# The second bias of the finished rows added by VectorE between its squares, in place of GpSimd

## What was changed

`finish` is gone from GpSimd. `add_bias2` on VectorE adds the second bias in four pieces of 128x512: one before `hidden(b, 7)`, one before `hidden(b, 8)`, two before `hidden(b, 9)` (all four before `hidden(b, 7)` in the last block). ScalarE's relu of the finished rows moves from two places, before `hidden(b, 2)` and before `hidden(b, 3)`, to one behind `hidden(b, 6)`. The transposes of those rows move from before `hidden(b, 6)` and `hidden(b, 10)` to before `hidden(b, 10)` and `hidden(b, 11)`. `finished` counts pieces, so that the store of a block's rows waits for four of them. GpSimd's in-order program keeps `residual(b)` inside `gather(R * b + 3)`.

```diff
@@ SyncE
-                        sp.wait_ge(finished, b + 1)
+                        sp.wait_ge(finished, J * (b + 1))
                         sp.dma_start(mid_blocks[b], res[:, :, :]).then_inc(stored, 16)
                         sp.wait_ge(stored, 16 * (b + 1))
...
+                    sp.wait_ge(rows1[R - 1].gathered, 16)
                     load_turned1(1, 1)
                     load1(1, 1)
-                    sp.wait_ge(finished, NB)
+                    sp.wait_ge(last_biased, len(TAIL))
@@ GpSimd
-                    def finish(b):
-                        pool.wait_ge(outs.ready, J * (b + 2) if b is not NB - 1 else J * NB + len(TAIL))
-                        pool.wait_ge(biases_copied, 2)
-                        pool.tensor_tensor(res[:, :, :], res[:, :, :],
-                                           bias2[:, :].unsqueeze(1).to_broadcast([P, J, D]), ALU.add).then_inc(finished, 1)
...
                     with pool.Fori(1, NB - 1) as b:
                         gather(R * b + 2)
-                        finish(b - 1)
-                        gather(R * b + 3, residual_of=b)
+                        gather(R * b + 3, between=lambda: residual(b))
                         gather(R * b + 4)
                     gather(R * NB - 1)
-                    finish(NB - 2)
                     residual(NB - 1)
...
-                    finish(NB - 1)
@@ ScalarE, body
                         summed(R * b + 1, 1, 0, (self_done, b + 1))
-                        if not head:
-                            act.wait_ge(normed_out, 16 * b)
-                            act.wait_ge(turned_made, J * b)
-                            outs.relu_on_scalar(act, b - 1, hn, res, (0, 1))
                         hidden(b, 2)
...
-                        if not head:
-                            outs.relu_on_scalar(act, b - 1, hn, res, (2, 3))
                         hidden(b, 3)
...
                         hidden(b, 6)
                         if head:
                             high_part(act, 6)
+                        else:
+                            act.wait_ge(normed_out, 16 * b)
+                            act.wait_ge(turned_made, J * b)
+                            outs.relu_on_scalar(act, b - 1, hn, res)
                         hidden(b, 7)
@@ VectorE
+                    def add_bias2(b, nodes_of):
+                        for j in nodes_of:
+                            dve.wait_ge(outs.ready, J * (b + 1) + j + 1)
+                            dve.tensor_tensor(res[:, j, :], res[:, j, :], bias2[:, :], ALU.add).then_inc(finished, 1)
...
+                        hidden(b, 6)
+                        if more_blocks:
+                            turn(b + 1, SQUARES[0:7])
                         if not head:
-                            dve.wait_ge(turned_out, 16 * Q * b)
-                            turn_normed(b - 1, hn, turned, range(2) if more_blocks else range(J))
-                        hidden(b, 6)
-                        if more_blocks:
-                            turn(b + 1, SQUARES[0:7])
+                            add_bias2(b - 1, range(1) if more_blocks else range(J))
                         hidden(b, 7)
+                        if not more_blocks:
+                            dve.wait_ge(turned_out, 16 * Q * b)
+                            turn_normed(b - 1, hn, turned, range(J))
                         if more_blocks:
                             stats(R * (b + 1))
                             turn(b + 1, SQUARES[7:11])
+                        if more_blocks and not head:
+                            add_bias2(b - 1, range(1, 2))
                         hidden(b, 8, not more_blocks)
...
                             turn(b + 1, SQUARES[11:]).then_inc(t_done, 2)
+                            if not head:
+                                add_bias2(b - 1, range(2, J))
                         hidden(b, 9, not more_blocks)
                         if more_blocks:
                             transposed(b + 1, 0)
                             if not head:
+                                dve.wait_ge(turned_out, 16 * Q * b)
+                                turn_normed(b - 1, hn, turned, range(2))
+                        hidden(b, 10, not more_blocks)
+                        if more_blocks:
+                            transposed(b + 1, 1)
+                            if not head:
                                 turn_normed(b - 1, hn, turned, range(2, J))
-                        hidden(b, 10, not more_blocks)
-                        if more_blocks:
-                            transposed(b + 1, 1)
                             summed_add(R * (b + 1), 0)
...
                     for m in range(KC):
+                        if m == 2:
+                            dve.wait_ge(outs.ready, J * NB + len(TAIL))
+                            for j in range(len(TAIL)):
+                                dve.tensor_tensor(res[:, j, :], res[:, j, :], bias2[:, :], ALU.add).then_inc(last_biased, 1)
```

More of the change, by code:

```diff
@@ L465, in build_program @@
             res_in, stored, finished = sem("res_in"), sem("stored"), sem("finished")
+            last_biased = sem("last_biased")
             normed_out, turned_made, turned_out = sem("normed_out"), sem("turned_made"), sem("turned_out")
@@ L626, in store_rounds, with gather @@
                                 pool.sem_inc(tables_free, 1)
-                    def gather(w, first=False, residual_of=None):
+                    def gather(w, first=False, between=None):
                         pool.wait_ge(rows.ready, w + 1)
@@ L640, in gather @@
                             store_rounds()
-                        if residual_of is not None:
-                            residual(residual_of)
+                        if between:
+                            between()
                         more.on_gpsimd(pool, rounds, w, (g_ready, KC * (w + 1)), last_row)
@@ L661, in _ @@
                     gather(2)
-                    gather(3, residual_of=0)
+                    gather(3, between=lambda: residual(0))
                     gather(4)
@@ L1018, in body @@
                             if not head:
-                                turn_normed(b - 1, hn, turned, range(2, J))
+                                dve.wait_ge(turned_out, 16 * Q * b)
+                                turn_normed(b - 1, hn, turned, range(2))
                         hidden(b, 10, not more_blocks)
@@ L1022, in body @@
                             transposed(b + 1, 1)
+                            if not head:
+                                turn_normed(b - 1, hn, turned, range(2, J))
                             summed_add(R * (b + 1), 0)
```

## The program it belongs to

```python
h = relu(layernorm(x))
out0 = h @ W_self + b_self
for r in range(3):
    agg = segment_sum(h[src] * (edge_type == r)[:, None], dst)
    out0 += relu((h + agg) @ W1[r] + b1[r]) @ W2[r] + b2[r]
x = x + out0                      # layer 0
h = relu(layernorm(x))
deg = 1 + in-degree;  norm = rsqrt(deg[src]) * rsqrt(deg[dst])
agg = segment_sum((h @ W_gcn)[src] * norm, dst) + b_gcn     # with self loops
x = x + agg @ W_dense + b_dense   # layer 1
```

## Baseline

| | |
|---|---|
| median of three runs | 1978.33 us |
| profiled execution, time | 1978.15 us |
| profiled execution, span | 1976.6 us |
| mean granted TensorE clock | 0.991 |
| TensorE matmul busy | 1895.0 us, 96% |
| VectorE busy | 1474.5 us, 75% |
| ScalarE busy | 790.6 us, 40% |
| GpSimd busy | 340.1 us, 17% |
| one block of layer 0 | 81.7 us |
| `residual` on GpSimd, 20 times | 92.3 us, 4614 ns each |
| `finish` on GpSimd, 20 times | 92.0 us, 4598 ns each |
| DMA in layer 0: res to mid, x to res | 4.3 us and 5.3 us to landing, 1024 KB each |

### Its profile

How to read it: one execution, slowest core, us unless ns; L and a number is a source line. 1 busy time by engine, 2 the same in 40 slices (tenths; PEclk the granted TensorE clock), 3 DMA queues, 4 the chain that set the end, 5 groups by cost and what they waited for, 6 DMA issues and landing times.

```text
span 1976.6 us, 26582 instructions
## 1 busy us (share of the span) xinstructions
PE 1895.0 (96%) x8276; PEld 1540.9 (78%) x8276; DVE 1474.5 (75%) x2931; ACT 790.6 (40%) x1348; POOL 340.1 (17%) x305
## 2 busy tenths in 40 slices
PE   7899999999999999999999999999999998699999
PEld 5677877878778787787877878778787787588887
DVE  6786786777777768777686776867868675687886
ACT  4434343353433434434434344343433444233232
POOL 1102021120210202202012021120211202422220
PEclk9999999999999999999999999999999998899999
DMA  5302132121321213212232122221222215678883
GB/s 178 115 25 72 50 113 72 45 71 50 113 72 46 72 51 113 71 46 70 65 99 72 47 73 69 92 71 49 76 75 73 71 26 161 203 268 293 290 276 139
DMA packets 130659, 199.36 MB, mean 101 GB/s; under 512 B 8859, under 2 KB 49835, under 8 KB 130256
## 3 DMA queue, kind: packets, MB, share of 16 engines
q1 hardware_dynamic: 120870, 177.45, 26.7%
q0 software_dynamic: 9600, 20.51, 3.5%
q10 hardware_dynamic: 42, 0.02, 0.0%
HBM read 125.45 MB, written 83.46 MB: 106 GB/s over the span
## 4 chain that ended last, share of the span: by engine, by line
PE 58%; DVE 19%; ACT 11%; issue 11%; DVEq 0%; DMA 0%; ACTq 0%; SPq 0%; POOL 0%; POOLq 0%
PE out_bank L283 13%; PE out_bank L284 13%; PE out_bank L285 13%; DVE ht L897 5%; PE hid_bank L283 5%; PE hid_bank L285 5%; PE hid_bank L284 5%; DVE sum_bank L922 3%; ACT h L277 2%; DVE nodes_stat L234 2%; ACT hid_bank L741 2%; ACT hid_hi L745 2%; ACT hn L277 2%; PE sum_bank L1213 2%; DVE hid_lo L935 2%
## 5 line engine op out<-in xcount | busy, mean ns | idle before, releaser
L283 PE MATMUL out_bank<-w_hi,hid_hi 128*128 128x512 f32 x936 | 370.1, 395 | 10.0 <-DVE hid_lo L935 6.5
L283 PE MATMUL hid_bank<-g_hi,w_hi 128*128 128x512 f32 (+1 forms) x960 | 370.2, 386 | 1.6 <-DVE g_lo L927 0.9
L935 DVE TENSOR_TENSOR hid_lo<-hid_bank,hid_hi 128x512 fp32r<-128x512 f32 x236 | 162.0, 687 | 279.2 <-ACT hid_hi L745 237.7
L284 PE MATMUL hid_bank<-g_lo,w_hi 128*128 128x512 f32 (+1 forms) x960 | 370.1, 386 | 0.0
L285 PE MATMUL hid_bank<-g_hi,w_lo 128*128 128x512 f32 (+1 forms) x960 | 369.6, 385 | 0.0
L284 PE MATMUL out_bank<-w_lo,hid_hi 128*128 128x512 f32 x936 | 365.3, 390 | 0.0
L285 PE MATMUL out_bank<-w_hi,hid_lo 128*128 128x512 f32 x936 | 365.2, 390 | 0.0
L741 ACT ACTIVATE hid_bank<-hid_bank,b_col 128x512 f32<-128x512 f32 x240 | 156.5, 652 | 204.7 <-PE hid_bank L285 204.5
L735 ACT ACTIVATE g_hi<-sum_bank 128x512 fp32r<-128x512 f32 x240 | 141.1, 599 | 206.7 <-DVE sum_bank L922 206.6
L283 PEld LDWEIGHTS out_bank<-w_hi,hid_hi 128*128 128x128 f32 x936 | 176.1, 188 | 60.3 <-DVE hid_lo L935 20.5
L897 DVE STREAM_TRANSPOSE ht<-h 32x512 f32<-32x512 f32 x304 | 213.5, 702 | 4.5
(11 more groups left out here) (199 smaller groups left out, 2565.3 us busy)
## 6 DMA issues: line engine op xcount, KB each, us to landing
turned<-turned SPq DMA_DIRECT2D x20, 1024.0 KB, 8.8
h<-in_x SPq DMA_DIRECT2D x19, 1024.0 KB, 5.2
res<-in_x SPq DMA_DIRECT2D x19, 1024.0 KB, 5.3
normed<-hn SPq DMA_DIRECT2D x19, 1024.0 KB, 4.3
mid<-res SPq DMA_DIRECT2D x19, 1024.0 KB, 4.3
turned<-turned SPq DMA_DIRECT2D x76, 256.0 KB, 4.0
res<-mid SPq DMA_DIRECT2D x19, 1024.0 KB, 6.3
out<-res SPq DMA_DIRECT2D x19, 1024.0 KB, 6.2
```

The source lines that it names most:

```text
L283: pe.matmul(bank, s_hi, m_hi, start=start, stop=False)
L284: pe.matmul(bank, s_hi, m_lo, start=False, stop=False)
L935: dve.tensor_tensor(lo, hid_bank[s % 2][:, 0:BN], hi.bitcast(F32), ALU.subtract)\
```

## Forecast, written ahead of the run

TensorE was taken to bound layer 0; per block -1.7 (old waits) + 2.3 (VectorE's additions) + 3.1 (late `res`) = +3.7 us, over 18 blocks +67 us, giving 2045 us, range 2012 to 2064 us.

## On the chip

The edit cost 4.0% of the run time.

The changed kernel takes 2058.07 us (median of four runs, 2055.28 to 2059.17), against 1978.64 us for the kernel before beside it: a ratio of 1.0401, 95% interval 1.0385 to 1.0417. It is 79.4 us slower; 2045 us was forecast, with a range of 2012 to 2064 us.

A forecast was written before the change was run, and what follows sets the result against it.

The forecast's parts named there:

- VectorE's additions: Steps 6 to 9, VectorE full: added pieces of about 0.69 us each make TensorE wait about 2.3 us at steps 8 and 9.
- the late tile: `res`: store, load and GpSimd's add take 14.7 us, now starting near 941.8, so the first bias ends near 956.4.
- the wait for the evacuation: Block's end: TensorE's next products, due near 954.0, need the first evacuation, near 957.1: a wait of 3.1 us.
- the waits of steps 3 to 5: TensorE's idle time behind a busy VectorE, slowed beside GpSimd's second-bias add; all 1.7 us per block expected back.
- its sum: Per block of layer 0: -1.7 + 2.3 + 3.1 = +3.7 us; over the loop's 18 blocks +67 us.
- Outside the loop: Last block and layer 1: expected to move by a few microseconds at most.
- The way to the other side: Store, load, add under 11 us, additions fit VectorE's gaps: 18 x -1.7 us, 1948 us; faster by over 0.2%: chance 0.10.

## Afterwards

### Why the prediction was right, and which of its sizes were off

The change makes the kernel 79.4 us slower, and the main cause is the tile `res`, handed on too late: in each block TensorE waits 3.3 us for it and loses 1.7 us more to a halved clock behind that wait, against 1.7 us for VectorE's additions and 2.3 us gained in steps 3 to 5. The prediction named the late tile and forecast 67 us. The evidence is two runs: with the same four additions on VectorE all placed before step 7 the kernel took 1980.2 us in place of 2058.1 us, and with only the 4.5 us of GpSimd's first-bias addition left out it took 1961.6 us. Each leaves VectorE's added work in place and removes the wait for the evacuation, and in neither does the granted clock fall within the loop. Point by point, in one block of 81.70 us before and 86.05 us after:

- **Right: the waits of steps 3 to 5 go.** The forecast was -1.7 us, the idle time of that stretch. Measured between the starts of neighbouring matmuls, what they cost beyond the usual 0.227 us was 2.3 us: each wait is followed by a slow restart that the busy columns count as work (one shown as 1.42 us is 1.80 us between starts). After the change that stretch has no wait left. Leaving out the second-bias addition alone in the kernel before gave 1937.1 us against 1976.4 us, 1.9 us a block (a wait with restart of about 0.35 us stays in step 5), and took VectorE's subtraction from 2.60 to 0.69 us with the relu untouched, so it was GpSimd's addition that held it. The Trainium skill, "SBUF — State Buffer", section "Who interferes with whom", says that a VectorE instruction with two SBUF inputs contends with a GpSimd instruction that reads SBUF, and that this is an exclusive lock. The trace agrees: the addition ended at 908.33, and the subtraction, begun at 906.29, ended 0.56 us later, as if it had run only then. Seven transposes beside such an addition took 4.98 us, as without it, and the low part at 904.92, which has one of its two inputs in a bank, kept its 0.69 us.
- **Right in mechanism, a little too high: VectorE's additions.** The forecast was that they make TensorE wait 2.3 us for the low parts of steps 8 and 9. It waits 0.96 and 0.53 us there; with the restarts and less the 0.3 us that already stood at step 8, the term is 1.7 us.
- **Right, and nearly to size: the late tile.** The chain from the last piece of the second bias through store, load and first bias was forecast at 14.7 us and takes 14.3 us. The wait for the evacuation was forecast at 3.1 us and is 3.1 us, 28.0 us in nine blocks, or 3.3 us with its restart.
- **Missing: what goes with that wait, TensorE's halved clock.** The sum ended with the wait. In the trace the granted clock is 0.50 of full speed, the 1.2 GHz level, in the 2 us behind it, and in the block shown 1.00 again from 999 us on; matmuls start 0.43 us apart instead of 0.227. The rest of the block's balance, 4.35 + 2.3 - 1.7 - 3.3, leaves 1.7 us for this, and a direct count agrees: over the loop, the matmuls in the stretches of halved clock start 31 us further apart in sum than at 0.227 us each, 1.7 us a block. Leaving out the first-bias addition removed wait and slow clock together and gave 5.1 us a block, near 3.3 + 1.7. No run changed the clock alone, but the loop's first wait, 3.05 us long, was followed by no halved clock, and the block behind it took 84.2 us, where the 16 that follow in the loop took 85.6 to 87.4 us. The Trainium skill, "TensorE: Matmul & The Clock Gate", section "What's actually happening", says the array's clock is gated to half unless activity releases it; by that rule a wait on TensorE can have a price after its end too, and this trace agrees with it for 17 of the 18 waits.

The step of the prediction that failed is therefore its sum, +3.7 us a block, in which the slow matmuls behind the new wait had no term and the removed waits were sized by idle time alone: -2.3 + 1.7 + 3.3 + 1.7 is +4.4 us. Times 18 that is 79 us; measured were 78.3 us in the loop. That 2058.1 us still fell inside the range of 2012 to 2064 us owes something to luck: the missing 1.7 us was partly made up by the old waits, worth 0.6 us more than forecast, and by the additions, which cost 0.6 us less. With only the clock added to the forecast's own terms the sum would have been +5.4 us a block, or about 2076 us.

Outside the loop the prediction expected a few microseconds at most, and the net is under 2 us, but two larger shifts hide in it. From the loop's last evacuation to that of the last block it is 72.1 us in place of 64.2 us, and from there to the end 300.1 us in place of 307.2 us. No run looked into either.

The way to the other side that the prediction named was that the reuse of the tile fits its new place. It needed under 11 us; the chain kept its 14.3 us. But even that would have left the additions: with the wait gone and they kept, the kernel that left out the first bias stood at 1961.6 us, not at 1948 us.

### What to carry to other kernels

Before work is moved to a later place, follow the buffer it releases: here additions that end 33 us later in the block than GpSimd's had (71.3 us behind the last evacuation's start, not 38.5 us) pushed a store, a load and another addition, 14 us in a row, against the next use of a single tile. Placing the same pieces in front of one step instead of three brought back 78 us. A wait on TensorE is priced by the distance between matmul starts around it, restart and clock included, not by the idle column. And an addition of two SBUF operands on GpSimd should be laid beside VectorE's transposes or its work from the banks, not beside its own two-operand SBUF work: leaving it out of step 3 gave 39 us; moved behind step 6, where the next one then met two subtractions, the kernel gained only 6 us.

### What the runs showed of the hardware that was not expected

Behind a wait of 2.95 us on TensorE the granted clock stood at 0.50 when the matmuls came back; around the waits of 1.42 us in the kernel before it stayed at 1.00. I had expected a wait of this length to cost its own length. The stay at 1.2 GHz differs from block to block: 0.43 us between starts from 995.81 to 998.37 in one block, from 1081.87 to 1086.99 in the next, which is 1.2 us and 2.4 us lost behind waits of 2.95 and 3.32 us. And behind the loop's first wait, 3.05 us, the clock stayed at 1.00. So the length of a wait alone did not settle what followed it here; averaged over the loop it came to 1.7 us a block.
